# Writing out the rolled loops of a two-layer language-model tower: five engines, 16 groups, no jumps

## The chip, the cores and the metric

The kernel runs on one core of a Trainium2 chip. The metric is the time of one execution on the device, in microseconds (us). The kernel before takes 457.27 us (median of 3 runs, 455.99 to 457.87). The engines are TensorE (PE; its weight loads are shown as PEld), VectorE (DVE), ScalarE (ACT), GpSimd (POOL) and SyncE (SP, here only a queue for DMAs). Each has its own instruction stream; they meet only at semaphores.

## The reference: what is computed

The input is 64 sequences of 128 tokens; the width is 64. Five layers follow one another, each but the first adding its output to a running state `h`:

```python
h = _L0_tok_ref(x, L0_tok_emb_table, L0_tok_W_in, L0_tok_b_oah)   # graph of equal tokens, position embedding
h = h + _L0_attn_ref(_layernorm(h), W_ih, W_hh, b_ih, b_hh)       # tanh recurrence over the 64 sequences
h = h + _L0_ffn_ref(_layernorm(h), ...)                           # 8 experts of 128, top 2, gelu
h = h + _L1_attn_ref(_layernorm(h))                               # softmax(x x^T / 8) x in each sequence
h = h + _L1_ffn_ref(_layernorm(h), ...)                           # 32 experts of 16, top 1, relu
```

The recurrence of the second layer runs over the sequences, in order:

```python
def step(h, xp_t):
    h_new = jnp.tanh(xp_t + h @ W_hh.T)
    return (h_new, h_new)
```

## The kernel before, in words

The 64 sequences are cut into NG = 16 groups of GS = 4. Everything that belongs to a group, 4 x 128 tokens, is worked on as tiles of 128 partitions by 4 x 64 (`H`, the running state), 64 by 512 (turned activations) or 128 by 512 (hidden units of one expert).

There are two phases. The front phase (first three layers) and the back phase (last two) are each a software pipeline. On every compute engine a function `front(i)` or `back(i)` lists the steps of round i, each for another group: `step(down, i - 4, 1)` is the down projection of expert 1 for group i - 4. `step` leaves a step out when its group lies outside 0 to 15.

`run` (L247 to L260) issues the rounds. Rounds 0 to `top` are written out, since some steps are still missing there; rounds `top + 1` to 15 are one rolled loop (`Fori`, L257), whose index is a register; the last `top` rounds are written out again. `top` is 4 on PE, ACT and POOL and 5 on DVE in the front phase; it is 5 on PE and ACT, 6 on DVE and 7 on POOL in the back phase. So rounds 5 (6 on DVE) to 15 of the front phase are rolled, and rounds 6 (7, 8) to 15 of the back phase. Inside a rolled loop a wait such as `wait_ge(gelu_rdy, m * 8 + 3)` needs its value computed in a register, and a tile such as `XS[:, bass.ts(m, GT)]` its address; these are instructions of their own (REGISTER_ALU, or an ISA instruction that shows as FUSED_REGOPS or MOVE in the trace). Some of them carry a wait that in a written-out round stands on the operation itself. `hold` (L241) adds a `nop` behind a wait only where the value is a register; it and `wait_pos` (L245) are where many of the register instructions are attributed.

The steps that matter here, with their lines:

- `expert_sum` on POOL (L378, L380): adds one pair of experts' products to `H`, four pairs (p = 0 to 3) a group; L380 waits for L378 of the same pair. `rstd_of` (L364 to L370) and `scale_w_in` (L385 to L390) are POOL's other steps.
- `weigh` on DVE (L1113): multiplies two experts' outputs from PSUM by their weights into `prod`; POOL waits for it. The step with p = 0 is at the middle of DVE's round.
- `hidden_low` on DVE (L1102), `top2` (L1019 to L1059) and `softmax8` (L1067 to L1096), `equal_tokens` (L973), `one_hot` (L966).
- `down` on PE (L691, L706) waits for `prod` to be written before it reuses the PSUM bank. `turn_x1` (L615) is PE's first step of a round.
- In the back phase `scores` (L753) on PE and `rstd_of` on POOL again.

SP issues the loads of token and position groups (L287, L288), one pair a group, each behind the landing of the last, in one rolled loop, and at the end the 16 stores of `out` (L300), each behind its group's `fin_rdy`, in another.

Of the kernel before, what the change touches and what calls it, by code (L numbers as in the profile page):

```python
# [5 lines left out]
def lm_tower_kernel(nc, tok, tok_cols, weights, emb_tail, out, COLS):  # L6
# [16 lines left out]
    NG = B // GS  # L23
# [11 lines left out]
    with ctx:  # L35
# [188 lines left out]
        def Hg3(g):  # L224
            return Hg(g).rearrange("p (s d) -> p s d", s=GS)
# [23 lines left out]
        def run(eng, round_, top, between=()):  # L249

            for i in range(top + 1):
                round_(i)
                if i < len(between) and between[i]:
                    between[i]()
            with eng.Fori(top + 1, NG) as i:  # L257
                round_(i)
            for i in range(NG, NG + top):
                round_(i)  # L260
# [11 lines left out]
        @block.sync  # L272
        def _(sp):
            sp.dma_start(tok_i[:, :], tok).then_inc(tok_ld, 16)
            sp.dma_start(tok_ci[:, :], tok_cols).then_inc(tok_ld, 16)
            early = COLS["_early"]
            sp.dma_start(W[:, 0:early], weights[:, 0:early]).then_inc(w_ld, 16)
            sp.dma_start(emb_last[:, :], emb_tail).then_inc(w_ld, 16)

            sp.wait_ge(pos_steps, 8)  # L280
            sp.dma_start(pos_dram, pos_h[:, :]).then_inc(pos_st, 16)
            sp.wait_ge(pos_st, 16)
            tok_flat = tok.rearrange("b t -> (b t)")
            pos_flat = pos_dram.rearrange("b t -> (b t)")

            def load_group(g):
                sp.dma_start(tok_b[:, bass.ts(g, GT)], tok_flat[bass.ts(g, GT)].partition_broadcast(P)).then_inc(grp_ld, 16)  # L287
                sp.dma_start(pos_b[:, bass.ts(g, GT)], pos_flat[bass.ts(g, GT)].partition_broadcast(P)).then_inc(grp_ld, 16)  # L288

            load_group(0)  # L290
            sp.dma_start(W[:, early:], weights[:, early:]).then_inc(w_late, 16)
            with sp.Fori(1, NG) as g:

                sp.wait_ge(grp_ld, g * 32)
                load_group(g)

            out_v = out.rearrange("b t d -> t b d")
            with sp.Fori(0, NG) as g:
                sp.wait_ge(fin_rdy, g + 1)
                sp.dma_start(out_v[:, bass.ts(g, GS), :], Hg3(g)).then_inc(out_st, 16)  # L300
            sp.wait_ge(out_st, 16 * NG)

        @block.gpsimd
        def _(pool):
# [88 lines left out]
            def front(i):  # L393
# [6 lines left out]
                step(expert_sum, i - 3, 0)  # L400

            run(pool, front, 4, (prepare_router, prepare_first))

            def add_context(a):
# [17 lines left out]
            def back(i):  # L422
# [4 lines left out]
                step(rstd_of, i, "att", x3_rdy)  # L427

            run(pool, back, 7)

        @block.scalar
        def _(act):
# [92 lines left out]
            act.activation(warm[:, :], neg_half[:, :], ACT.Gelu)  # L525
            act.wait_ge(prep, 1)
            run(act, front, 4)

            def x3T_out(a):
# [777 lines left out]
```

## Time and profile before

| | |
|---|---|
| median of 3 runs | 457.27 us (455.99 to 457.87) |
| span of the profiled execution | 460.0 us; no other time of that execution is given |
| instructions in it | 14562 |
| busy: PE, DVE, ACT, POOL | 86%, 85%, 71%, 67% |
| records on PE | 4208 matmuls and 4208 weight loads |
| chain that ended last | PE 43%, DVE 29%, issue 14%, ACT 5%, POOL 3% |
| mean granted TensorE clock | 0.931 |

The page cuts the span into 40 slices of 11.5 us. The front phase fills slices 1 to 27, its rolled rounds slices 7 to 22; the back phase fills the rest, its rolled rounds slices 33 to 38. "Busy" counts an instruction from start to end in the record, so an operation that is held up inside the engine counts as busy.

### The profile page before, as it was taken

Reading aid. Unit: us, or ns where it says so; the run is one execution under the profiler, and the core shown is the slowest. Engines: PE = TensorE matmul, PEld = TensorE weight load, DVE = VectorE, ACT = ScalarE, POOL = GpSimd, SP = SyncE. Lnnn points to the kernel's source line nnn. Section 1 sums busy time; section 2 is a strip of 40 time slices with the busy share of each in tenths; the row PEclk is TensorE's granted clock in tenths of the full one; section 3 lists DMA queues with packets and bytes.
Section 4 is the critical chain, followed back from the end, with each engine's and each line's share of the span. In section 5 each row is a group of like instructions: output and inputs, shape, how many; then the busy total and the mean of one; then the engine's idle time right before and its main releaser. Section 6 shows DMA issues by size and latency. Waiting matters only on the chain.

```text
span 460.0 us, 14562 instructions
## 1 busy us (share of the span) xinstructions
PE 394.2 (86%) x4208; PEld 292.8 (64%) x4208; DVE 393.2 (85%) x1558; ACT 326.7 (71%) x803; POOL 307.2 (67%) x530
## 2 busy tenths in 40 slices
PE   0238999999999999999999999854589999999996
PEld 0125577676677676767667767633477778777764
DVE  4386679999969999999996989986348999999995
ACT  1134689889869888988985978833447888887763
POOL 5376338766847866866784775774676788878731
PEclk9999999999869999999996999985558999999999
DMA  1733332000000000000000000000000000000011
GB/s 45 225 93 94 101 105 70 3 0 0 0 0 0 0 0 0 0 0 0 0 0 0 0 2 2 2 2 0 0 0 2 14 11 23 23 12 23 14 36 36
DMA packets 13787, 10.77 MB, mean 23 GB/s; under 512 B 9344, under 2 KB 11584, under 8 KB 13632
## 3 DMA queue, kind: packets, MB, share of 16 engines
q1 hardware_dynamic: 13760, 10.45, 8.1%
q8 instruction: 13, 0.21, 0.2%
q14 instruction: 14, 0.11, 0.1%
HBM read 8.33 MB, written 2.11 MB: 23 GB/s over the span
## 4 chain that ended last, share of the span: by engine, by line
PE 43%; DVE 29%; issue 14%; ACT 5%; POOL 3%; DMA 2%; DVEq 2%; POOLq 0%; SPq 0%; ACTq 0%
PE ps_dn L706 5%; PE ps_t L753 5%; DVE hTl L1102 4%; PE ps_x L820 4%; PE ps_t L760 4%; DVE prod L1113 3%; DVE graph L973 3%; PE ps_t L746 2%; ACT x L438 2%; PE ps_xp L623 2%; DMA W<-weights 2%; PE ps_dn L805 2%; PE ps_up L678 2%; PE ps_dn L691 2%; PE ps_up L679 1%
## 5 line engine op out<-in xcount | busy, mean ns | idle before, releaser
L489 ACT ACTIVATE hT<-ps_up,W 128x512 f32<-128x512 f32 x128 | 85.6, 680 | 6.6 <-PE ps_up L679 5.4
L378 POOL TENSOR_TENSOR H<-H,prod 128x256 f32 (+1 forms) x64 | 52.1, 814 | 45.8 <-DVE prod L1113 42.8
L706 PEld LDWEIGHTS ps_dn<-W,hT 128*128 128x128 f32 x512 | 69.1, 197 | 5.6 <-ACT hT L489 0.6
L706 PE MATMUL ps_dn<-W,hT 128*128 128x64 f32 x512 | 66.0, 273 | 0.0
L380 POOL TENSOR_TENSOR H<-H,prod 128x256 f32 (+1 forms) x64 | 51.7, 807 | 8.3 <-POOL H L378 3.3
L678 PE MATMUL ps_up<-XS,w_hi 128*128 (+1 forms) x128 | 51.5, 402 | 0.8 <-ACT hT L489 0.8
L679 PE MATMUL ps_up<-XS,w_lo 128*128 (+1 forms) x128 | 51.3, 401 | 0.0
L1113 DVE TENSOR_TENSOR prod<-ps_dn,CW 128x512 f32<-128x512 f32 x64 | 43.7, 683 | 3.2 <-PE ps_dn L706 1.8
L1102 DVE TENSOR_TENSOR hTl<-hT,hTh 128x512 f16<-128x512 f32 x64 | 45.6, 713 | 0.7 <-ACT hTh L495 0.6
L495 ACT ACTIVATE hTh<-hT 128x512 f16<-128x512 f32 x64 | 40.3, 630 | 1.5
L438 ACT ACTIVATE x<-H,nmr_att,rstd_att 128x64 f32 (+1 forms) x64 | 22.9, 429 | 18.7 <-POOL nmr_att L370 9.5
L473 ACT ACTIVATE state<-ps_xp,rnn_bias 128x64 f32<-128x64 f32 x64 | 19.8, 310 | 22.1 <-PE ps_xp L623 20.9
L691 PE MATMUL ps_dn<-b_parts,ones 96*128 96x512 bf16 x64 | 25.2, 393 | 7.7 <-DVE prod L1113 7.6
L623 PEld LDWEIGHTS ps_xp<-state,whh_bd 128*128 128x128 f32 x128 | 23.5, 219 | 12.6 <-issue 9.8
L706 PE MATMUL ps_dn<-w_hi,hTh 128*128 128x64 f16 x256 | 30.3, 196 | 0.6 <-DVE hTl L1102 0.6
L706 PEld LDWEIGHTS ps_dn<-w_hi,hTh 128*128 128x128 f16 x256 | 24.4, 100 | 9.2 <-DVE hTl L1102 1.5
L706 PE MATMUL ps_dn<-w_hi,hTl 128*128 128x64 f16 x256 | 30.2, 196 | 0.0
L706 PE MATMUL ps_dn<-w_lo,hTh 128*128 128x64 f16 x256 | 30.2, 196 | 0.0
L447 ACT ACTIVATE pe_sq<-ps_t 64x128 f32<-64x128 f32 x64 | 16.4, 263 | 18.5 <-PE ps_t L590 18.4
L438 ACT ACTIVATE x<-H,nmr_rnn,rstd_rnn 128x64 f32 (+1 forms) x64 | 23.0, 433 | 8.8 <-POOL nmr_rnn L370 8.8
L623 PE MATMUL ps_xp<-state,whh_bd 128*128 128x64 f32 x128 | 28.4, 308 | 0.4 <-ACT state L473 0.4
L706 PEld LDWEIGHTS ps_dn<-w_lo,hTh 128*128 128x128 f16 x256 | 23.7, 100 | 7.7 <-issue 1.1
(226 smaller groups left out, 1366.5 us busy)
## 6 DMA issues: line engine op xcount, KB each, us to landing
tok_b<-tok SPq DMA_DIRECT2D x16, 256.0 KB, 2.9
pos_b<-pos_scratch SPq DMA_DIRECT2D x16, 128.0 KB, 3.2
out<-H SPq DMA_DIRECT2D x16, 128.0 KB, 2.0
W<-weights SPq DMA_DIRECT2D x1, 1740.0 KB, 8.8
W<-weights SPq DMA_DIRECT2D x1, 161.0 KB, 2.3
tok_i<-tok SPq DMA_DIRECT2D x1, 32.0 KB, 2.1
tok_ci<-tok_cols SPq DMA_DIRECT2D x1, 32.0 KB, 2.0
emb_last<-emb_tail SPq DMA_DIRECT2D x1, 24.0 KB, 2.1
```

The lines of the kernel that those rows point to most:

```text
L378: pool.tensor_tensor(Hg3(m), Hg3(m), prod[:, k, :, 0, :], ALU.add).then_inc(sum_a, 1)
L380: pool.tensor_tensor(Hg3(m), Hg3(m), prod[:, k, :, 1, :], ALU.add).then_inc(sum_b, 1)
L438: last = act.activation(dst[:, s, 0:D], Hg(g)[:, s * D:(s + 1) * D], ACT.Identity, bias=nmr[k][:, s:s + 1], scale=rstd[k][:, s:s + 1])
L489: act.activation(hT[:, e % 4, :], ps_up[e % 2][:, :], ACT.Gelu, bias=w("b1")[:, e:e + 1], scale=1.0 / WS).then_inc(gelu_rdy, 1)
L495: act.activation(hTh[:, e // 2 % 2, :], hT[:, e % 4, :], ACT.Copy).then_inc(high_rdy, 1)
L623: pe.matmul(ps_xp[:, k * HALF:(k + 1) * HALF], whh_bd[:, :], state[:, prev, :], start=False, stop=True, skip_group_check=True).then_inc(st ...
L678: pe.matmul(ps_up[e % 2][:, :], w1_hi[:, e * H1:(e + 1) * H1], xs, start=True, stop=False)
L679: pe.matmul(ps_up[e % 2][:, :], w1_lo[:, e * H1:(e + 1) * H1], xs, start=False, stop=True).then_inc(up_mm, 1)
L691: pe.matmul(ps_dn[p % 2][:, :], ones3[:, :], b2_parts[:, 2 * p * D:(2 * p + 2) * D].unsqueeze(1).broadcast_to([96, GS, 2 * D]), start=True ...
L706: last = pe.matmul(ps_dn[p % 2][:, c:c + D], hid[:, s * T:(s + 1) * T], wgt, start=False, stop=True, skip_group_check=True)
L1102: dve.tensor_tensor(hTl[:, e // 2 % 2, :], hT[:, e % 4, :], hTh[:, e // 2 % 2, :], ALU.subtract).then_inc(low_rdy, 1)
L1113: dve.tensor_tensor(prod[:, p % 2, :, :, :], ps_dn[p % 2][:, :].rearrange("p (s k d) -> p s k d", s=GS, k=2), cw.unsqueeze(3).broadcast_to ...
```

## The change

The three `Fori` loops become Python loops. The same instructions are issued in the same order on every engine; values and addresses are constants.

```diff
@@ run @@
-            with eng.Fori(top + 1, NG) as i:
+            for i in range(top + 1, NG):
                 round_(i)
@@ block.sync @@
-            with sp.Fori(1, NG) as g:
+            for g in range(1, NG):
 
                 sp.wait_ge(grp_ld, g * 32)
                 load_group(g)
...
-            with sp.Fori(0, NG) as g:
+            for g in range(0, NG):
                 sp.wait_ge(fin_rdy, g + 1)
                 sp.dma_start(out_v[:, bass.ts(g, GS), :], Hg3(g)).then_inc(out_st, 16)
```

On POOL, in the middle of a front round, from the scaling of `w_in` to the first experts' sum behind it, the order before is this (names are output<-inputs; the bracket holds the semaphores waited for):

```order
L245 REGISTER_ALU
L385 TENSOR_SCALAR pe_sc<-pe_ss 64x4 [waits ss_rdy]
L386 ISA
L387 TENSOR_TENSOR pe_rn<-pe_sc,neg_half 64x4 [waits pool_t]
L388 REGISTER_ALU
L390 TENSOR_TENSOR w_in_n<-W,pe_rn 64x256 [waits hn_mm,pool_t]
L376 ISA
L245 REGISTER_ALU [waits sum_b]
L378 ISA [waits prod_rdy]
L378 TENSOR_TENSOR H<-H,prod 128x256
L380 TENSOR_TENSOR H<-H,prod 128x256 [waits sum_a]
```

and with the change it is this:

```order
L385 TENSOR_SCALAR pe_sc<-pe_ss 64x4 [waits ss_rdy]
L387 TENSOR_TENSOR pe_rn<-pe_sc,neg_half 64x4 [waits pool_t]
L390 TENSOR_TENSOR w_in_n<-W,pe_rn 64x256 [waits hn_mm,pool_t]
L378 TENSOR_TENSOR H<-H,prod 128x256 [waits prod_rdy,sum_b]
L380 TENSOR_TENSOR H<-H,prod 128x256 [waits sum_a]
```

No operation moved against another; six register instructions are gone, and the waits for `sum_b` and `prod_rdy` now stand on the addition itself.

On DVE, at the end of a front round, up to the last weighing (L1113) and the jump, the order before is this:

```order
L1101 ISA
L1102 TENSOR_TENSOR hTl<-hT,hTh 128x512 [waits high_rdy]
L1072 REGISTER_ALU
L1073 SCALAR_TENSOR_TENSOR lroot<-lth,lrec 128x32 [waits sm_steps]
L1043 REGISTER_ALU
L1044 TENSOR_TENSOR cand<-rest,lmax 128x32 [waits top_steps]
L1076 REGISTER_ALU
L1077 TENSOR_TENSOR lroot<-lroot 128x32 [waits sm_steps]
L1109 REGISTER_ALU
L1113 ISA [waits sum_b,dn_mm]
L1113 TENSOR_TENSOR prod<-ps_dn,CW 128x512
L257 REGISTER_ALU
```

and with the change, into the next round, it is this:

```order
L1102 TENSOR_TENSOR hTl<-hT,hTh 128x512 [waits high_rdy]
L1073 SCALAR_TENSOR_TENSOR lroot<-lth,lrec 128x32 [waits sm_steps]
L1044 TENSOR_TENSOR cand<-rest,lmax 128x32 [waits top_steps]
L1077 TENSOR_TENSOR lroot<-lroot 128x32 [waits sm_steps]
L1113 TENSOR_TENSOR prod<-ps_dn,CW 128x512 [waits sum_b,dn_mm]
L1048 TENSOR_TENSOR rank<-cand,rank 128x32 [waits top_steps]
```

Again the operations stand as they stood; the register instructions between them are gone and the waits of L1113 moved onto the operation.

## Rows read from the trace of the kernel before

**Rows 1.** The page: 40 slices of the span, TensorE clock and traffic.
```profile
PEclk9999999999869999999996999985558999999999
GB/s 45 225 93 94 101 105 70 3 0 0 0 0 0 0 0 0 0 0 0 0 0 0 0 2 2 2 2 0 0 0 2 14 11 23 23 12 23 14 36 36
```
**Rows 2.** Busy time of each engine by stretch: written-out round, rolled rounds.
```profile
core 0: us, PE busy (x) PEld busy (x) DVE busy (x) ACT busy (x) POOL busy (x), PEclk, DMA share, GB/s
57.37:71.30 13.93, 13.93 (x146) 10.62 (x145) 10.71 (x50) 12.72 (x35) 6.68 (x12) 1.00 0.32 100
...
175.08:191.12 16.04, 15.05 (x166) 11.25 (x165) 15.81 (x64) 14.06 (x38) 11.82 (x20) 1.00 0.00 0
...
123.27:143.01 19.74, 19.48 (x166) 14.30 (x165) 15.21 (x64) 14.22 (x38) 11.88 (x20) 0.74 0.00 0
```
**Rows 3.** POOL in time, rolled: start, duration, line, operation, idle before.
```profile
104.43 0.72 POOL L378 TENSOR_TENSOR H<-H,prod 128x256 f32 x1
...
109.91 0.73 POOL L378 TENSOR_TENSOR H<-H,prod 128x256 f32 x1 [0.22 <-POOL H L380]
110.80 1.09 POOL L380 TENSOR_TENSOR H<-H,prod 128x256 f32 x1
114.25 0.96 POOL L378 TENSOR_TENSOR H<-H,prod 128x256 f32 x1 [2.37 <-DVE prod L1113]
```
**Rows 4.** POOL in time, the same steps in its last written-out round.
```profile
72.56 0.72 POOL L378 TENSOR_TENSOR H<-H,prod 128x256 f32<-128x256 f32 x1
...
77.71 0.73 POOL L378 TENSOR_TENSOR H<-H,prod 128x256 f32<-128x256 f32 x1
78.52 0.78 POOL L380 TENSOR_TENSOR H<-H,prod 128x256 f32<-128x256 f32 x1
```
**Rows 5.** DVE in time, rolled, over the end of a round.
```profile
190.60 0.16 DVE L1067 TENSOR_SCALAR lden<-lth 128x32 f32<-128x32 f32 x1
...
193.14 0.49 DVE L1081 TENSOR_TENSOR lexp<-lroot 128x32 f32<-128x32 f32 x1
193.55 0.17 DVE L1051 TENSOR_REDUCE lmax<-rank 128x4 f32<-128x32 f32 x1
```
**Rows 6.** DVE in time, the same steps written out, POOL still rolled.
```profile
258.19 0.17 DVE L1067 TENSOR_SCALAR lden<-lth 128x32 f32<-128x32 f32 x1
...
260.61 0.62 DVE L1081 TENSOR_TENSOR lexp<-lroot 128x32 f32<-128x32 f32 x1
261.15 0.17 DVE L1051 TENSOR_REDUCE lmax<-rank 128x4 f32<-128x32 f32 x1
```
**Rows 7.** Busy time by stretch, before and in the low clock.
```profile
119.90:123.60 3.70, 2.95 (x23) 2.16 (x21) 3.70 (x13) 3.67 (x9) 3.24 (x6) 1.00 0.00 0
123.60:133.80 10.20, 10.20 (x67) 7.24 (x67) 8.54 (x36) 5.78 (x12) 6.50 (x11) 0.51 0.00 0
```
**Rows 8.** Chain of waits, back phase: starts of L753, rolled rounds.
```profile
372.21 1.08 PE ps_t L753 x8
379.53 1.09 PE ps_t L753 x8
...
401.58 1.08 PE ps_t L753 x8
408.97 1.08 PE ps_t L753 x8
```
**Rows 9.** POOL in time, back phase, two rolled rounds.
```profile
371.92 1.04 POOL L368 TENSOR_TENSOR rstd_att<-ve_att,neg_half 128x4 f32<-128x4 f32 x1 [0.16 <-POOL nm_att L365]
...
379.33 1.04 POOL L368 TENSOR_TENSOR rstd_att<-ve_att,neg_half 128x4 f32<-128x4 f32 x1 [0.16 <-POOL nm_att L365]
```
**Rows 10.** The loop's line L257: the jump on PE, duration min/median/max ns.
```profile
L257 PEldq COMPARE_BRANCH  x21: 76/208/242, 86.8 to 432.1; - x21
```
**Rows 11.** The page's queues, and busy time by stretch with a code fetch.
```profile
q8 instruction: 13, 0.21, 0.2%
...
279.20:280.40 1.20, 1.20 (x13) 1.17 (x12) 0.81 (x2) 1.20 (x4) 1.12 (x2) 1.00 0.06 14
```

## The prediction

> **What bounds the kernel now.** I read the slices of the page first. The rolled front rounds fill slices 7 to 22, and there the traffic is zero [rows 1], so no transfer bounds them; the TensorE clock falls twice inside them (slices 11 and 21) and once between the phases [rows 1]. Next I read the busy time by round. A rolled front round takes 16.04 us, and DVE is busy for 15.81 of it, PE for 15.05, ACT for 14.06, POOL for 11.82 [rows 2]. PE's last written-out round, with the same work of PE, took 13.93 us [rows 2], so PE could go faster; at full clock DVE sets the round.
>
> But DVE's busy time is not all work. In the timeline of POOL, its additions follow one another without a pause worth the name, apart from one idle stretch of 2.37 us a round, which ends with DVE's weighing [rows 3]. An addition that takes 0.72 us elsewhere takes 1.09 us there [rows 3], and DVE's `lexp` of 32 elements a partition takes 0.49 or 0.62 us where `lmax` beside it takes 0.17 [rows 5, 6]. These two engines hold each other up: POOL's chain from the weighing to its last addition, then a short piece of DVE up to the next weighing, close the round. So the round shortens by what POOL's chain loses, and DVE's own savings count only where no held operation swallows them.
>
> In the back phase the chain of waits runs through PE without a gap: from one L753 to the next 7.32 us, in later rounds 7.39 us [rows 8]. POOL's own round is 7.41 us [rows 9]; PE leads until it has caught up with POOL, and then POOL sets the pace.
>
> **The change, part by part.**
>
> POOL, front rounds. The trace has both forms of the same steps. Rolled, from the addition after `w_in` to the start of the last addition is 110.80 - 104.43 = 6.37 us [rows 3]; written out it is 78.52 - 72.56 = 5.96 us [rows 4]. The last two steps show where it goes: 0.89 against 0.81 us [rows 3, 4], and 0.22 us of idle before an addition that waits only for its own engine [rows 3]. That is 0.41 us a round in 6.4 us of the 13.7 us in which POOL is not waiting; the other half has few register instructions on additions, and the trace shows its written-out form only with held operations in it. I give it nothing. If it saved as much again, the round would gain 0.8.
>
> DVE, front rounds. From `lden` over the jump to the operation behind `lexp`, rolled: 193.55 - 190.60 = 2.95 us [rows 5]. Written out, with POOL still rolled: 261.15 - 258.19 = 2.96 us [rows 6]. DVE reaches `lexp` 0.12 us sooner (2.54 against 2.42), and `lexp` is held 0.13 us longer (0.49 against 0.62). So written-out code on DVE alone gives nothing here, and 0 a round is the lower end of this term. With POOL written out too, the hold ends sooner. I take POOL's 0.41 us, since this comes from rows on both sides and DVE has at least 0.12 us to give in each such stretch. The Trainium skill (SBUF — State Buffer, SBUF: two separate sides) says that the port pair shared by the two engines is an exclusive lock held for a whole instruction; the held `lexp` agrees, and by that rule a gain of DVE alone is worth 0 and a gain of POOL its full size.
>
> Nine of the eleven rolled rounds run at full clock: 9 x 0.41 = 3.7 us (0 to 7.2).
>
> The other two rounds hold the falls of the clock. The round from 123.27 takes 19.74 us, 3.7 more than the others [rows 2], with the clock at 0.51 for 10.2 us and PE busy all of that time [rows 7]. There PE's array sets the pace and register instructions hide behind it; only the rest of the round gains. I give 0.2 us each, 0.4 together (0 to 0.8).
>
> PE and ACT lose their register instructions and PE its jump, 0.208 us at the median, 21 times in both phases [rows 10]. At full clock PE waits for DVE every round, ACT has 2 us a round free [rows 2]: nothing on the path. Had they no such cover, the jumps alone would be 21 x 0.2 = 4 us; DVE is that cover, and since PE's floor is below 14 us, it stays.
>
> Back phase. PE's 7.32 us are array time; a written-out round cannot go below it. POOL's 7.41 falls below 7.32, so the later rounds go from 7.39 to 7.32: five such rounds (the chain shows them from 394 to 431 us), 5 x 0.07 = 0.35 us (0 to 0.7, if the early rounds also gain).
>
> SP. The loads run a group ahead of need, no DVE wait for them lies inside the rolled rounds, and the final store gains a register operation or two: 0.
>
> Code. Written out, PE's stream has to be fetched. On the page q8 brings 13 packets in 0.21 MB [rows 11], 16 KB each. The written-out rounds and one body of each loop hold about 3,300 PE records by my estimate (8416 less ten further turns of 331 [rows 2] and nine of about 200), some 250 a packet, so 8416 need about 34 packets, 21 more. Each takes 0.06 x 16 engines x 1.2 us = 1.15 us of one DMA engine, and while one came, PE was busy 1.20 of 1.20 us [rows 11]. At about one fetch in 12 us of front and in 5 us of back, in idle DMA engines [rows 1], they stay hidden: 0. The price without cover is under the rivals.
>
> Sum, against the profiled execution: 460.0 - 3.7 - 0.4 - 0.35 = 455.55, which is 0.97% less. The median of the runs is 457.27, below the profiled span; the same share of it gives 452.8 us.
>
> **A rule that would make it more.** No instruction packets show in the rolled slices (traffic zero [rows 1]), and the jump on PE ends in 0.08 to 0.24 us [rows 10]. The Trainium skill (Runtime: NRT & Kernel Launch, Instruction fetch mechanics) says that a taken branch whose target lies outside the fetched window forces a fetch before the engine goes on. If each of the 21 turns had that price on the path, taken from rows as 1.15 us, the change would save 24 us: 433 us. The rows speak against it; 1%.
>
> **The rivals.**
>
> 1. The falls of the clock go. The clock drops after a stretch in which PE was busy 2.95 of 3.70 us [rows 7]; the same stretch in other rounds passes without a fall, so it is a near thing. Shorter rounds with fewer gaps on PE may pass it every time. Against it: PE still waits for DVE's weighing once a round, since both gain alike. Each fall avoided gives 3.7 us: 449.1 with one left, 445.5 with none. 18%.
>
> 2. The lock swallows it. As in rows 5 and 6, additions and DVE operations meet in another order and the holds grow by what the register instructions gave: 0 a round in front, 0.35 in back, 456.9 us. 13%.
>
> 3. A further fall of the clock, since rounds of 15.6 us meet the same near thing more often: 452.8 + 3.7 = 456.5 us; two more, 460.2. 9%, of which 2% for two.
>
> 4. Slower, by code fetches: PE uses up a packet faster than the next one lands, at its densest in the back rounds. From about half of the 21 exposed (12 us) the loss outweighs the gain by far; all exposed it is 21 x 1.15 = 24 us, 477 us; the point from which it decides is four exposed (4.5 us), and with eight it is 457.5, with twelve 462. Speaking for it: PE's body was never fetched in a steady round before. Against: rows 11, and written-out rounds of PE as short as the rolled ones. 5%.
>
> 5. It does nothing, because the register instructions ran ahead of their engines throughout. Rows 3 and 4 speak against it: 457.3 us, 2%.
>
> **How the numbers follow.** The forecast, 452.8 us, has 52%, with a range of its own from 450.0 to 454.8. A measurement of this kernel can tell about 0.5% from no change, so faster means below 455.0, slower above 459.6. Faster: 52% + 18% + 1% and some of the mixed cases (a further fall together with a larger gain), 73%. Same: rivals 2, 3 and 5 and the milder part of 4, 21%. Slower: 6%, the rest of 4 and two more falls. The range from 447.0 to 456.9 leaves out the case with no fall at all, and those above.
>
> **What would show it.** Right: in the busy time by round a front round at full clock takes 15.5 to 15.75 us; POOL's stretch of rows 3 takes 5.95 us and its idle stretch stays near 2.4; no FUSED_REGOPS or jumps in the loop's place; q8 near 34 packets and PE busy through them; back rounds 7.32 us throughout; two stretches of half clock in front. Wrong: a front round of 16.0 us with longer held DVE operations (rival 2), a PE idle of about 1 us that nothing releases, once in 250 records (rival 4), or one, none or three low stretches in front (rivals 1 and 3).

## The result and the profile after

The changed kernel takes 445.73 us (median of 4 runs, 444.54 to 453.7) against 457.51 for the kernel before (455.99 to 457.87); the ratio is 0.972 (95% interval 0.967 to 0.977). One of the four runs, 453.7 us, lies more than 1.5% above the fastest; such runs of any kernel are left out of the ratios and of all medians and counts from here on, which puts the changed kernel at 444.68 us. The forecast was 452.8 us, with a range down to 447.0. The gain is more than twice the 4.5 us of the sum.

The page of the kernel after, TensorE's clock, traffic and the queues that bring code (it answers [rows 1, 11]):

```profile
span 445.1 us, 12329 instructions
...
PEclk9999999999999999999999999975559999999999
GB/s 38 236 107 92 105 108 71 1 3 1 1 4 1 2 2 1 2 2 3 1 1 3 1 2 1 2 1 1 0 0 3 15 26 14 25 15 27 13 38 37
...
q8 instruction: 33, 0.54, 0.5%
q14 instruction: 29, 0.24, 0.2%
```

No slice of the rolled rounds' place shows a lower clock; before there were two falls there. In the rolled rounds' place code now comes nearly all the time, 1 to 4 GB/s, in 33 packets on q8 over the whole kernel.

Busy time by stretch, a front round of after at full clock (answers [rows 2]; columns: length, busy and instructions of PE, PEld, DVE, ACT, POOL, then clock, DMA share, GB/s):

```profile
156.77:172.04 15.27, 14.72 (x167) 11.20 (x166) 14.69 (x63) 13.65 (x38) 12.96 (x20) 1.00 0.01 3
```

The round fell from 16.04 to 15.27 us, not to 15.63. DVE lost 1.1 us of busy time with the same operations; POOL *gained* 1.1 us.

The timeline of POOL, after (answers [rows 3]): start, duration, operation, idle before.

```profile
158.55 1.04 POOL L378 TENSOR_TENSOR H<-H,prod 128x256 f32<-128x256 f32 x1 [0.92 <-DVE prod L1113]
...
165.23 0.72 POOL L378 TENSOR_TENSOR H<-H,prod 128x256 f32<-128x256 f32 x1
...
172.01 0.90 POOL L380 TENSOR_TENSOR H<-H,prod 128x256 f32<-128x256 f32 x1
```

From the addition after `w_in` to the start of the last addition it is now 172.01 - 165.23 = 6.78 us. It was 6.37 [rows 3] and was forecast at 5.95. POOL's idle time before the weighing fell from 2.37 to 0.92. So POOL's stretch is longer and the round shorter: POOL's chain did not set the round.

What happened on DVE shows in the middle of a round, before and after. The timeline of DVE before:

```profile
187.84 1.26 DVE L1037 SCALAR_TENSOR_TENSOR rest<-pick,ldiff 128x32 f32<-128x32 f32 x1
...
189.31 0.76 DVE L973 SCALAR_TENSOR_TENSOR graph<-tok_b,tok_c,later 128x128 f16<-128x128 f32 x1
190.00 0.68 DVE L1113 TENSOR_TENSOR prod<-ps_dn,CW 128x512 f32<-128x512 f32 x1
190.60 0.16 DVE L1067 TENSOR_SCALAR lden<-lth 128x32 f32<-128x32 f32 x1
```

and after:

```profile
194.61 0.17 DVE L1037 SCALAR_TENSOR_TENSOR rest<-pick,ldiff 128x32 f32<-128x32 f32 x1
...
195.02 0.32 DVE L973 SCALAR_TENSOR_TENSOR graph<-tok_b,tok_c,later 128x128 f16<-128x128 int32 x1
195.26 0.68 DVE L1113 TENSOR_TENSOR prod<-ps_dn,CW 128x512 f32<-128x512 f32 x1
196.41 0.18 DVE L1067 TENSOR_SCALAR lden<-lth 128x32 f32<-128x32 f32 x1 [0.47 <-ACT lth L482]
```

`rest` and `graph` were held for 1.1 and 0.45 us and are free now. (So these two engines meet not only at semaphores: an operation that has begun can be held by the other engine.) And DVE, which never waited there, waits 0.47 us for ACT's `lth`: in this place the next engine sets the pace.

The account of the two profiled executions, from the starts of DVE's addition of the states (L1006), the 16 of the front phase, and of `y` in the back phase: 460.0 - 445.1 = 14.9 us. Of these 14.4 lie between the first and last L1006 (240.2 against 225.7), 0.6 between the first and last `y`, and -0.1 in the rest. Of the 14.4, the two rounds with a fall of the clock give 7.9 beside their own shortening, and the shorter rounds 6.5; the latter is 0.77 us in each steady round, less 0.88 once, which is told below. In the back phase the chain of waits steps by 7.32 us (answers [rows 8]), as forecast:

```profile
372.70 1.09 PE ps_t L753 x8
380.02 1.08 PE ps_t L753 x8
387.35 1.08 PE ps_t L753 x8
```

The medians differ by less than the profiled executions, since the profiled one of before had two falls and most of its runs have one. The mean granted clock of a run tells which; in the profiled executions of all the kernels here it is 0.931 where the page shows two falls in the front phase, 0.939 to 0.946 where it shows one and 0.949 or more where it shows none. Of 64 runs of before taken beside the experiments, 23 had 0.948 or more and a median of 453.97 us, 41 had less (0.942, mostly) and for 40 of them, with one fall, the median is 457.65. A fall costs 3.7 us, and it stands in the middle run of before. After has none: of the 12.8 us between 457.51 and 444.68, 3.7 are the fall and 9.1 are left for the rounds. The profiled pair gives 7.0 for them (14.9 less 7.9); the profiled run of after, 446.78 us, is more than 2 us longer than the two others, so the rounds' share is known to some 2 us only.

### The profile page after: what moved, and what is told of

Read it like the earlier page. It is cut to its first block, busy times and chain, and to the rows that moved or that the text cites. A ratio compares the mean times of both kernels' runs of the same rounds, so it can differ in the third digit from the quotient of the medians.

```text
span 445.1 us, 12329 instructions
## 1 busy us (share of the span) xinstructions
PE 382.3 (86%) x4208; PEld 286.4 (64%) x4208; DVE 381.3 (86%) x1558; ACT 321.8 (72%) x803; POOL 321.9 (72%) x530
## 4 chain that ended last, share of the span: by engine, by line
PE 38%; DVE 30%; ACT 10%; POOL 10%; issue 8%; DMA 2%; POOLq 0%; SPq 0%; ACTq 0%; DVEq 0%
DVE hTl L1102 7%; PE ps_t L753 5%; ACT x L438 5%; DVE prod L1113 4%; PE ps_x L820 4%; PE ps_t L760 4%; POOL rstd_rnn L368 3%; ACT hT L489 2%; POOL H L378 2%; PE ps_t L746 2%; PE ps_dn L706 2%; DMA W<-weights 2%; DVE H L999 2%; PE ps_dn L805 2%; DVE x_parts L960 2%
## 5 line engine op out<-in xcount | busy, mean ns | idle before, releaser
L378 POOL TENSOR_TENSOR H<-H,prod 128x256 f32<-128x256 f32 x64 | 54.6, 853 | 28.9 <-DVE prod L1113 27.4
L380 POOL TENSOR_TENSOR H<-H,prod 128x256 f32<-128x256 f32 x64 | 52.9, 826 | 5.0
L1102 DVE TENSOR_TENSOR hTl<-hT,hTh 128x512 f16<-128x512 f32 x64 | 54.1, 846 | 0.7 <-ACT hTh L495 0.6
L678 PE MATMUL ps_up<-XS,w_hi 128*128 128x512 f16 x128 | 49.5, 387 | 0.8 <-ACT hT L489 0.8
L679 PE MATMUL ps_up<-XS,w_lo 128*128 128x512 f16 x128 | 49.3, 385 | 0.0
L1113 DVE TENSOR_TENSOR prod<-ps_dn,CW 128x512 f32<-128x512 f32 x64 | 43.2, 675 | 0.9 <-POOL H L380 0.9
L438 ACT ACTIVATE x<-H,nmr_att,rstd_att 128x64 f32<-128x64 f32 x64 | 22.9, 430 | 17.7 <-POOL nmr_att L370 9.5
L438 ACT ACTIVATE x<-H,nmr_rnn,rstd_rnn 128x64 f32<-128x64 f32 x64 | 22.9, 431 | 14.6 <-POOL nmr_rnn L370 14.6
L623 PEld LDWEIGHTS ps_xp<-state,whh_bd 128*128 128x128 f32 x128 | 21.2, 206 | 12.6 <-issue 8.5
L820 PE MATMUL ps_x<-f_hi,f1h 128*128 128x64 f16 x256 | 27.8, 193 | 0.3
L820 PE MATMUL ps_x<-f_hi,f1l 128*128 128x64 f16 x256 | 27.8, 193 | 0.0
L820 PE MATMUL ps_x<-f_lo,f1h 128*128 128x64 f16 x256 | 27.7, 193 | 0.0
```

Of the source, the lines that this page charges most:

```text
L378: pool.tensor_tensor(Hg3(m), Hg3(m), prod[:, k, :, 0, :], ALU.add).then_inc(sum_a, 1)
L380: pool.tensor_tensor(Hg3(m), Hg3(m), prod[:, k, :, 1, :], ALU.add).then_inc(sum_b, 1)
L438: last = act.activation(dst[:, s, 0:D], Hg(g)[:, s * D:(s + 1) * D], ACT.Identity, bias=nmr[k][:, s:s + 1], scale=rstd[k][:, s:s + 1])
L623: pe.matmul(ps_xp[:, k * HALF:(k + 1) * HALF], whh_bd[:, :], state[:, prev, :], start=False, stop=True, skip_group_check=True).then_inc(st ...
L678: pe.matmul(ps_up[e % 2][:, :], w1_hi[:, e * H1:(e + 1) * H1], xs, start=True, stop=False)
L679: pe.matmul(ps_up[e % 2][:, :], w1_lo[:, e * H1:(e + 1) * H1], xs, start=False, stop=True).then_inc(up_mm, 1)
```

## The experiments

Two questions: which engine's written-out code gives the 0.77 us a round, and what made the falls go? In kernels that add lines to the code, line numbers stand a little higher; names are the same.

### One engine at a time

Four kernels start from before. Three write out one engine's loops in both phases; the fourth leaves the loops and adds two spare matmuls where TensorE waits at L691, the bias product at the head of `down`, for the weighing of DVE:

```diff
-            with eng.Fori(top + 1, NG) as i:
-                round_(i)
+            if out:                        # one of pool, dve, pe
+                for i in range(top + 1, NG):
+                    round_(i)
+            else:
+                with eng.Fori(top + 1, NG) as i:
+                    round_(i)
```
```diff
             # fill2, in the up projection
+                if e == 3:
+                    for _ in range(2):
+                        pe.matmul(ps_up[e % 2][:, :], w1_hi[:, e * H1:(e + 1) * H1], xs, start=True, stop=True)
                 pe.matmul(ps_up[e % 2][:, :], w1_hi[:, e * H1:(e + 1) * H1], xs, start=True, stop=False)
```

Expected of POOL alone, DVE alone, PE alone, and the filled wait:

> Only POOL's two loops are written out; all others stay rolled. Theory P (POOL's register instructions and the chain of POOL set the front round, as the prediction had it): a front round at full clock falls from 16.04 to about 15.6 us, the kernel to about 453 us. Theory D (DVE's register instructions set it, POOL only follows): the round stays at 16.0 us. Theory S (no engine alone; the two have to change together, since each holds the other at the shared port): 15.8 to 16.0 us. The falls of the TensorE clock stay two.

> Only DVE's two loops are written out. Theory P: the front round stays at 16.0 us, the freed time reappears as longer held operations. Theory D: the round falls to about 15.3 us by itself, the kernel to 449 to 452 us. Theory S: 15.8 to 16.0 us. Two falls of the clock.

> Only PE's two loops are written out. Theories P, D and S all say: the round stays at 16.0 us, since PE waits for DVE in each. Theory T (PE's register instructions and its jump lie on the chain through the turn of x1 and the scores): the round falls by 0.2 us or more. For the clock: if PE's short gaps at its jump and register instructions are what makes it fall, one fall or none instead of two, 3.7 us each.

> The kernel before with two more matmuls of 512 columns in each group's up projection of expert 3, written to a bank that the real ones write anew right behind; they fill 0.43 us of PE's wait for the weighing, and the result does not change. Theory G (the clock falls because of this gap on PE, once a round): no fall of the clock in the rolled rounds, rounds of 16.04 us all through, the kernel 7 us faster, about 450 us. Theory N (the falls have nothing to do with this gap): two falls, the time unchanged or up to 2 us longer.

| written out | time us (median, runs) | ratio, interval | steady front round | late back round | runs with a fall |
|---|---|---|---|---|---|
| POOL | 451.83 (6) | 0.991 (0.984 to 0.997) | 15.82 | 7.32 | 1 |
| DVE | 447.51 (2) | 0.982 (0.963 to 1.000) | 15.36 | 7.41 | 0 |
| PE | 458.68 (5) | 1.005 (0.999 to 1.011) | 16.05 | 7.42 | 4 |
| none, two spare matmuls | 454.84 (6) | 0.998 (0.994 to 1.002) | 16.04 | 7.41 | 0 |

DVE alone gives 0.68 us a round, POOL alone 0.22, PE nothing; PE's written-out stream did not take the falls away either. The time of DVE alone rests on two runs, and its interval just touches no change; its gain is read from the rounds of the trace. With POOL alone its stretch falls to 172.87 - 166.90 = 5.97 us, 0.40 shorter (the forecast was 0.41), but its idle time grows from 2.37 to 3.12 us. The timeline of POOL in that kernel:

```profile
166.90 0.72 POOL L382 TENSOR_TENSOR H<-H,prod 128x256 f32<-128x256 f32 x1
...
172.87 0.73 POOL L384 TENSOR_TENSOR H<-H,prod 128x256 f32<-128x256 f32 x1
176.71 1.04 POOL L382 TENSOR_TENSOR H<-H,prod 128x256 f32<-128x256 f32 x1 [3.12 <-DVE prod L1117]
```

The matmuls of the last kernel take nothing (rounds of 16.04 as before), and none of its 6 runs has a fall, where before has one in two of three. They cut TensorE's wait at L691 from 0.67 us to 0.23.

### All but one

> Everything written out but VectorE's loops. Theory 'VectorE's own stream sets the round': the front rounds fall back to about 15.8 us (as with only GpSimd written out), at least one fall of the clock may return in some runs, 451 to 456 us. Rival from the prediction ('only GpSimd's saving counts, VectorE's is worth nothing'): the same 15.27 us as with all written out, 446 us.

> Everything written out but GpSimd's loops. If VectorE's written-out stream carries the gain: front rounds 15.35 us, back rounds 7.41 us, no fall of the clock, about 447.5 us. By the prediction's own step (the gain is GpSimd's 0.41 us a round) the front rounds would be 16.0 us and the time 457 us.

Without DVE: 452.45 us, ratio 0.994 (0.990 to 0.998), rounds of 15.83 to 15.85. Without POOL: 449.39 us, 0.987 (0.979 to 0.995), rounds of 15.35. Both are the rounds of one engine alone: PE, ACT and SP add nothing to the front phase. So the 0.77 is DVE's 0.68 and 0.09 of POOL's 0.22. In the kernel without DVE 3 of 8 runs have a fall; without POOL none of 3.

### What in DVE's stream costs

DVE's rounds stand one after another here, without a jump, on the base of DVE alone written out; registers come back in three doses. `dve_reg` takes the round's index from a register, for waits and addresses; `dve_waits` only for waits; `dve_addr` only for addresses.

```diff
+                index = nc.alloc_registers(...)
+                nc.regs_mov(index, top + 1)
+                for _ in range(top + 1, NG):
+                    round_(nc.snap(index, min_val=top + 1, max_val=NG - 1))
+                    nc.regs_alu(index, index, 1, op=ALU.add)
```

> VectorE's rounds stand one after another without a jump, as in the run with only VectorE written out, but each takes its index from a register, so all its waits and addresses are computed by register instructions as in the kernel before (44 a front round); the other engines keep their loops. With only VectorE written out the front round was 15.36 us, in the kernel before 16.04. Theory 'the register instructions': front rounds 16.0 us, and about 457 us with one fall of the clock (453 with none). Theory 'the jump and the stream behind it': front rounds 15.4 us, about 447.5 us. In between: both have a share.

> VectorE alone written out with constant addresses, but the value of nearly every wait is computed in a register (34 register instructions a front round instead of 44 before and none in the run with only VectorE written out). If each register instruction ahead of a small operation costs its own time: 34/44 of 0.68 us, front rounds of about 15.9 us. If the cost sits with the address computations of the large operations (the ISA records) or the jump: 15.4 us.

> VectorE alone written out, with constant waits, but every address that depends on the round is computed in a register (19 register instructions a front round; before had 44, the run with computed waits 34). Theory 'address instructions': the ISA instruction ahead of a large operation is what costs, front rounds near 16.0 us. Theory 'two orders of VectorE and GpSimd': what counts is whether `rest` reaches VectorE before GpSimd starts `w_in_n`; the addresses ahead of it (the addition of the states and three of the statistics) delay it by some 0.2 to 0.3 us, so the round either flips to 15.9 to 16.0 with `rest` held for 1.26 us, or stays at 15.4 to 15.5 with `rest` at 0.18.

Busy time by stretch, a steady round of each (columns as above), in the order `dve_reg`, `dve_waits`, `dve_addr`:

```profile
187.93:203.97 16.04, 15.04 (x166) 11.24 (x165) 15.81 (x64) 14.07 (x38) 11.82 (x20) 1.00 0.00 1
```
```profile
186.42:201.87 15.45, 14.89 (x166) 11.22 (x164) 14.84 (x64) 13.70 (x37) 12.60 (x20) 1.00 0.00 1
```
```profile
182.75:198.68 15.93, 14.98 (x166) 11.22 (x166) 15.82 (x64) 14.05 (x39) 11.71 (x20) 1.00 0.00 1
```

The first is before's round in every column, to within 0.01 us: the jump costs nothing, the register instructions cost all of it. (Times: 459.47 us, ratio 1.007, 1.002 to 1.012; `dve_waits` 449.21 in one run, while the profiled one, 456.31, holds an early round of 22.2 us, 6.8 more than elsewhere, and two others took as long; `dve_addr` 453.98, 0.995, 0.991 to 0.999.) Alone, the 34 that only make up wait values cost 0.09 us (15.36 to 15.45), the 19 that make up addresses 0.57 (15.36 to 15.93); together 0.66 of the 0.68. The table splits the round at the start of the first weighing (p = 0); both parts are differences of starts in DVE's timeline, with what is held longest in each.

| kernel | L1006 to weighing | weighing to L1006 | held in the first part |
|---|---|---|---|
| before | 10.46 | 5.59 | rest 1.26, graph 0.76, lexp 0.49, picks 0.60, lpick 0.64 |
| only POOL; all but DVE | 10.23, 10.25 | 5.59, 5.59 | rest 1.03, graph 0.68, pick 0.66, hTl 1.22 |
| `dve_addr` | 10.49 | 5.44 | as before |
| `dve_waits` | 10.16 | 5.29 | hTl 0.94, picks 0.76, lpick 0.64, x_parts 0.93 |
| only DVE | 10.07 | 5.30 | hTl 0.94 and 1.23, lpick 0.64, x_parts 0.94 |
| after | 9.99 | 5.28 | hTl 0.90 and 1.22, lpick 0.64, CW 0.71 |

In the second part DVE is held by nobody. Its length is 5.59 in every kernel with all the registers, 5.44 with those for addresses only, and 5.28 to 5.30 with those for waits only or with none. So here the two kinds do not add up: 0.15 us for addresses, nothing for waits, 0.30 for both. The 0.30 us can be read as gaps in front of operations whose length is the same. DVE before, in the second part:

```profile
198.45 0.60 DVE L942 BATCH_NORM_STATS2 bn_rnn<-H 128x6 f32 x4
199.14 0.38 DVE L948 BATCH_NORM_AGGREGATE mv_rnn<-bn_rnn 128x2 f32<-128x6 f32 x4
199.51 0.69 DVE L1113 TENSOR_TENSOR prod<-ps_dn,CW 128x512 f32<-128x512 f32 x1
...
200.59 0.18 DVE L1019 TENSOR_REDUCE lmax<-logit 128x4 f32<-128x32 f32 x1
200.76 0.35 DVE L973 SCALAR_TENSOR_TENSOR graph<-tok_b,tok_c,later 128x128 f16<-128x128 f32 x1
```

and after:

```profile
204.75 0.59 DVE L942 BATCH_NORM_STATS2 bn_rnn<-H 128x6 f32<-128x64 f32 x4
205.38 0.38 DVE L948 BATCH_NORM_AGGREGATE mv_rnn<-bn_rnn 128x2 f32<-128x6 f32 x4
205.68 0.66 DVE L1113 TENSOR_TENSOR prod<-ps_dn,CW 128x512 f32<-128x512 f32 x1
...
206.72 0.19 DVE L1019 TENSOR_REDUCE lmax<-logit 128x4 f32<-128x32 f32 x1
206.83 0.34 DVE L973 SCALAR_TENSOR_TENSOR graph<-tok_b,tok_c,later 128x128 f16<-128x128 int32 x1
```

From one start to the next: 0.69, 0.37 and 0.17 us before, 0.63, 0.30 and 0.11 after. It is 0.04 to 0.07 us in each of five places; four lie behind short operations, 0.1 to 0.4 us of work, the fifth (0.04) behind that weighing. `dve_addr` has only the last two, ahead of a `graph` each, 0.07 and 0.04. That would fit a sequencer that runs ahead behind long operations and is caught up with behind short ones; the lengths are shown, this reason is not. Behind the other long ones (`hTl`, `onehot`) there is nothing.

### Is the order of the holds a cause?

The first part gave 0.39 of the 0.68 us, and there the two sets of held operations differ. `rest` looked like the switch: before, it comes 0.09 us behind the start of POOL's `w_in_n`, after, 0.57 us ahead of it. Three kernels move it. `rest_early` is before with `rest` ahead of the statistics; `rest_late` and `rest_later` are after with it further back.

```diff
@@ rest_early, from before @@
+                step(top2, i - 4, 6)
                 step(stats_in, i - 3, "moe", h2_rdy)
-                step(top2, i - 4, 6)
@@ rest_late, from after (rest_later: also behind weigh) @@
-                step(top2, i - 4, 6)
                 step(stats_out, i - 3, "moe")
                 step(equal_tokens, i - 1, 3)
+                step(top2, i - 4, 6)
                 step(weigh, i - 5, 2)
```

> The kernel before, all loops rolled, with one step of VectorE's front list moved: `rest` (top2 step 6) stands ahead of the statistics of the second norm instead of behind them, 0.6 us earlier. In the trace of before it reaches VectorE 0.09 us behind the start of GpSimd's `w_in_n` and takes 1.26 us instead of 0.18. Theory 'order of the holds': `rest` now runs free and the front round falls to 15.4 to 15.6 us, although every register instruction and jump is still there; about 449 to 453 us. Theory 'register instructions': the round stays at 16.0 us, 457 us.

> All written out, with the same step moved the other way: `rest` stands behind the aggregation and the fourth graph operation, 0.65 us later, so that it meets GpSimd's `w_in_n` again, which starts 0.56 us behind it in the written-out kernel. Theory 'order of the holds': `rest` is held for about 1 us, front rounds 15.7 to 16.0 us without any register instruction, 451 to 455 us. Theory 'register instructions': the round stays at 15.27 us, 446 us.

> All written out, with `rest` moved further back, behind the third weighing, 1.2 us later than in the written-out kernel; in the run with the smaller move it still got through 0.1 us ahead of `w_in_n` and was not held, so that run did not try the theory. Theory 'order of the holds': `rest` now meets GpSimd's `w_in_n` or addition, is held for 0.4 to 1.1 us, and the front round grows to 15.7 to 16.0 us. Theory 'register instructions alone': 15.3 to 15.4 us, as the run with the smaller move.

`rest_early`: 453.88 us, ratio 0.991 (0.988 to 0.994), rounds of 15.93; none of its 10 runs has a fall, and that makes most of its ratio, since the runs of before without a fall take 453.97. `rest_late`: 447.4, 0.980 (0.974 to 0.987), 15.38; `rest` starts there 0.08 us behind the recorded start of `w_in_n`, as near as before, and is not held; `w_in_n` takes 0.74 us there instead of 0.63. So this one tried nothing (and shows that a recorded start on POOL does not tell to a tenth of a microsecond who comes first). `rest_later`: 446.1, 0.977 (0.972 to 0.982), 15.28. DVE in `rest_early`:

```profile
183.33 0.19 DVE L1037 SCALAR_TENSOR_TENSOR rest<-pick,ldiff 128x32 f32<-128x32 f32 x1
...
184.54 0.65 DVE L973 SCALAR_TENSOR_TENSOR graph<-tok_b,tok_c,later 128x128 f16<-128x128 f32 x1
...
188.66 0.53 DVE L1054 TENSOR_TENSOR pick<-rank,lmax 128x32 f32<-128x32 f32 x1
...
189.33 1.23 DVE L1102 TENSOR_TENSOR hTl<-hT,hTh 128x512 f16<-128x512 f32 x1
```

and in `rest_later`:

```profile
195.51 0.69 DVE L1037 SCALAR_TENSOR_TENSOR rest<-pick,ldiff 128x32 f32<-128x32 f32 x1
196.12 0.17 DVE L1067 TENSOR_SCALAR lden<-lth 128x32 f32<-128x32 f32 x1
```

In the first `rest` is free and the round loses 0.11 us of the 0.68: the holds move on to `graph`, `pick`, `hTl` and `CW`. In the second `rest` is held for 0.5 us and the round stays: the hold fills the time in which DVE waited for `lth`. So my theory fell. Which operations are held follows from where DVE and POOL stand; it is worth about 0.1 us, not the gain.

### Putting lost time back

One spare reduction of 128x512 a round on DVE (0.60 us from start to start), in after, ahead of the third weighing or behind the first:

```diff
+            def more(i):
+                if 6 <= i < NG:
+                    dve.tensor_reduce(spare[:, :], w("w2").rearrange("p (s d) -> p s d", s=8), AX.X, ALU.max)
 ...
                 step(equal_tokens, i - 1, 3)
+                more(i)                    # more_ahead
                 step(weigh, i - 5, 2)
 ...
                 step(weigh, i - 5, 0)
+                more(i)                    # more_behind
```

> All written out, with one spare reduction of 128x512 on VectorE (its result is not used; some 0.6 us) ahead of the third weighing in each of the ten rounds from 6 to 15, where TensorE waits for that weighing at L691. Front rounds 15.6 to 16.0 us, 450 to 453 us. Theory 'TensorE's wait at L691 brings the clock down': the wait of 0.7 us or more is back, and with it a fall of the clock in half of the runs or more (mean clock 0.94 instead of 0.954, 3.7 us more). Theory 'something else': no falls.

> The same spare reduction, but behind the first weighing of the round, so that the delay reaches TensorE elsewhere. Front rounds of the same length, 15.6 to 16.0 us. Theory 'TensorE's wait at L691': no falls, 449 to 452 us, 0 to 2 us under the run with the reduction ahead of the third weighing. Theory 'longer rounds bring falls wherever TensorE waits': as many falls as there.

`more_ahead`: 446.17 us, ratio 0.977 (0.972 to 0.982), rounds of 15.28: a whole operation of 0.6 us for nothing. `more_behind`: 457.18, 1.001 (0.997 to 1.005), rounds of 16.20 to 16.36. DVE in `more_ahead`:

```profile
195.24 0.68 DVE L1102 TENSOR_REDUCE spare<-W 128x8 f32<-128x512 f32 x1
195.84 0.68 DVE L1118 TENSOR_TENSOR prod<-ps_dn,CW 128x512 f32<-128x512 f32 x1
196.44 0.17 DVE L1068 TENSOR_SCALAR lden<-lth 128x32 f32<-128x32 f32 x1
```

The wait for `lth` is gone and `lden` starts where it did. Behind the first weighing there is no such slack: 0.6 us of work costs 0.9 to 1.1 us, since the first part falls back to held `rest` and `graph` too (1.00 and 0.69). It is the pattern of before. A rule that fits these rows: between L1006 and `lth` after has half a microsecond to give, the second part has none, and what is lost there comes back as holds in the first part.

For the clock the pair did not do what I wanted: `more_ahead` made no wait at L691 (and no fall in 4 runs). `more_behind` has a fall in 2 of 7 runs, though TensorE waits only 0.60 us at L691 and 0.52 at another place (L647).

### The fall between the phases

Both kernels stand at half clock for some 40 us between the phases. `fill_turn` gives TensorE spare matmuls there, 40 in the long wait and a few ahead of each step that waits for ACT in rounds 0 to 3 of the back phase; `fill_once` has only the 40.

```diff
+            def fill(count):
+                for _ in range(count):
+                    pe.matmul(ps_f1[1][:, :], w1_hi[:, 0:P], w1_hi[:, 0:GT], start=True, stop=True)
             def back(i):
+                early_round = isinstance(i, int) and i < 4
+                if i == 0:
+                    pe.wait_ge(gelu_rdy, NG * 8)
+                    fill(40)
 ...
+                    fill(3)                # ahead of context, i > 0
+                    fill(6)                # behind context, i > 0
+                    fill(3)                # ahead of scores
```

> All written out, plus spare matmuls of 512 columns into a PSUM bank that is free there (40 where TensorE waits 9.2 us between the phases, 9 more in each of the next three rounds ahead of steps that wait for ScalarE, 3 in the first); their results are never read. In the written-out kernel the granted clock stands at 0.50 from 295 to 334 us. If TensorE's idle time between the phases is what brings the clock down, it stays at full speed there and the back phase's first rounds shorten: TensorE's fp32 products there take 258 ns at half clock and half of that at full, some 1 us in each of the first stages' chains, 3 to 6 us in all: 440 to 443 us. If not, or if that stretch waits for VectorE and GpSimd anyway, 446 us, or more where the spare matmuls stand in the way.

> All written out, with only the 40 spare matmuls in TensorE's 9.2 us of waiting between the phases, none in the three rounds behind it (the run with both took 437.2 us at full clock throughout). If the long wait alone brings the clock down: 437 us, clock 1.0. If the short waits of the first back rounds do it too (TensorE is busy 60% of the time there): the clock falls a few microseconds into the back phase, and the time lies between, 439 to 445 us.

`fill_turn` takes 437.21 us (436.8 to 438.64), ratio 0.958 (0.953 to 0.963): 7.5 us under after, the fastest kernel here. `fill_once` takes 445.83, no better than after; against it `fill_turn` is 8.6 us faster. Three of the four runs of `fill_turn` have a mean clock of 1.0; the longest has 0.992, so a run can still hold a stretch of lower clock. The clock of `fill_turn` and of `fill_once`:

```profile
PEclk9999999999999999999999999999999999999999
```
```profile
PEclk9999999999999999999999999798559999999999
```

The chain of waits, the step L753 (the scores) of the first back rounds, after and `fill_turn`:

```profile
302.54 2.08 PE ps_t L753 x8
310.60 2.09 PE ps_t L753 x8
...
336.08 1.08 PE ps_t L753 x8
```
```profile
301.24 1.16 PE ps_t L753 x8
307.15 1.16 PE ps_t L753 x8
...
325.96 1.09 PE ps_t L753 x8
```

The products take 1.1 instead of 2.1 us, and the first rounds 6 instead of 8. I had expected 3 to 6 us in all. The matmuls in the long wait alone only put the fall off.

## Why the prediction was wrong, step by step

- **"Written-out code on DVE alone gives nothing": the step that failed.** It was read from one stretch, `lden` to behind `lexp` [rows 5, 6], 2.95 against 2.96 us. The stretch itself was read rightly; with DVE alone written out it still takes 2.86. But it was carried to a whole round. The gain lies outside it: 0.30 us in the part between the weighing and L1006, where no hold could swallow it, and the holds of `rest` and `graph` ahead of it. The rows of that second part were in the trace of before, with their gaps of 0.06 us, and were not read. The rule I drew on (the Trainium skill, SBUF — State Buffer, SBUF: two separate sides) says that one engine keeps the shared pair of ports for a whole instruction while the other waits; the holds here agree, `rest` at 1.26 against 0.17 shows them again; that a gain of DVE alone is then worth nothing was my step, and 0.68 us a round contradict it.
- **POOL's term.** Its stretch lost what was forecast (0.40 us, alone), but the round gained 0.22 alone and 0.09 beside DVE. I took the idle time that ends with DVE's weighing as a link of POOL's chain; it was the sign that POOL waits for DVE. It grew to 3.12 us with POOL alone written out.
- **The falls of the clock.** Two stretches of half clock were forecast for the front rounds, and none came. Rival 1 had 18% and 445.5 us for no fall left, beside the 444.68 measured. That nearness is luck: its sum takes two falls (7.4 us) and 4.45 us from a median that holds one fall, where the runs give 3.7 us for one fall and 7 to 9 for the rounds. The mechanism, falls that go when rounds shorten, was named; that none of the runs would have one was not seen. Nor was it seen that the profiled execution of before, with two falls, stands for few of its runs.
- **PE's floor.** PE's written-out round was put at 13.93 us "with the same work" [rows 2]. That stretch holds 146 matmuls, the rolled round 166. From the start of L615 to the next in that round, 57.16 to 72.46, it is 15.30 us, and PE is busy in all of it. So PE's floor below 14 us is not in the rows, and PE had less cover than the prediction thought. The term of nothing came out right even so (16.05 us with PE alone written out).
- **Where that leaves the cause.** Shown: none of 25 runs with rounds under 15.5 us has a fall (`fill_turn` not counted), two spare matmuls at L691 remove them at 16.04 us, and they are missing in all 10 runs of `rest_early` too, at 15.93 us. So it is not the length of the round. TensorE's waits in a steady round, in before, `dve_addr`, `rest_early` and after:

```profile
190.73 0.39 PE L691 MATMUL ps_dn<-b_parts,ones 96*128 96x512 bf16 x1 [0.67 <-DVE prod L1113]
...
186.73 0.39 PE L720 MATMUL ps_dn<-b_parts,ones 96*128 96x512 bf16 x1 [0.61 <-DVE prod L1153]
...
192.49 0.40 PE L654 MATMUL ps_r<-ident_h,x_parts 128*128 128x128 f16 x4 [0.65 <-DVE x_parts L960]
...
195.35 0.60 PE L615 MATMUL ps_x<-ident,x 128*64 128x128 f32 x4 [0.55 <-ACT x L438]
```

  (L720 is the place of L691 there.) Sorted by the wait at L691: 0.66 or 0.67 us (before, `dve_reg`, PE alone) has falls in 51 of 77 runs; 0.55 to 0.61 (POOL alone, all but DVE, `more_behind`, `dve_addr`) in 6 of 31; 0.23 or none in 0 of 41, although `rest_early` waits as long elsewhere. That speaks for the wait at L691. It does not show it: `dve_addr` has 0.61 us and no fall in 10 runs, `more_behind` 0.60 and falls in 2 of 7. This stays open.
- **Right:** PE, ACT, SP and the jumps at nothing on the path; back rounds of 7.32 us, and by POOL's stream (7.32 with POOL alone written out, 7.41 and 7.42 with DVE or PE alone); 33 packets on q8 for the 34 forecast, and PE's rounds no longer for them (16.05 us with PE alone written out); no register operations left in the loops' place. Rivals 2 to 5 and the rule on taken branches did not come about: `dve_reg` puts the jump on DVE at 0.00 us a round.
- **The sum in its place.** Without a fall on either side, 453.97 against 444.68 us, the change gives 9.3 us, and 7.0 in the profiled pair, where the sum had 4.45; the missing fall gives another 3.7.

## What to carry to other kernels

Compare a written-out round with a rolled one in every part of the round, above all where no other engine interferes; one stretch in which two engines hold each other up says nothing about the rest. Register arithmetic in a rolled loop, for addresses above all, can cost the engine that sets the round time, here some 0.06 us in a place, mostly behind short operations; look for a start-to-start distance that is longer than in the written-out round. Before shortening anything, ask how many falls of TensorE's clock the middle run has: here filling TensorE's waits gave some 8 us, as much as the shorter rounds.

## What was not expected of the hardware

- One round of after is 0.88 us longer than the others. DVE in it:

```profile
209.71 0.60 DVE L942 BATCH_NORM_STATS2 bn_moe<-H 128x6 f32<-128x64 f32 x4 [0.36 <-issue]
...
210.64 1.25 DVE L973 SCALAR_TENSOR_TENSOR graph<-tok_b,tok_c,later 128x128 f16<-128x128 int32 x1
```

  DVE stands for 0.36 us with nothing to wait for, and `graph` then is held for 0.9. It comes at the same instruction in all seven kernels whose DVE stream is constant and as long as after's, and at that place in none with register instructions or with one more operation a round (`more_ahead`, `more_behind`). `dve_addr` and `dve_waits` have such stands elsewhere, 0.26 to 0.28 us, and their rounds do not grow by them. That points to the fetch of code, but the transfer nearest to it comes a microsecond later (210.5 to 211.0 us); it was not tried.
- On DVE 34 register instructions that make up wait values cost 0.09 us a round, 19 that make up addresses 0.57.
- TensorE's granted clock stays at 2.4 GHz over the whole profiled span, a mean of 1.00, in the kernel that adds to after nothing but matmuls in TensorE's waits (`fill_turn`); two levels, 1.2 and 2.4 GHz, appear in all the others.
